# The opening of a four-layer graph attention kernel: both halves normalised and transposed together, head 0's exponents on all partitions

### What does this kernel compute?

```python
h = relu(layernorm(x))
Wh = h @ W                       # 2048 x 128
s1 = Wh @ a1; s2 = Wh @ a2
e = leaky_relu(s1[:, None] + s2[None, :], 0.2)
att = softmax(where(adj > 0, e, NEG), axis=-1)
hp = elu(att @ Wh)               # 2048 x 2048 times 2048 x 128
x = x + concat(hp of 8 heads) @ W_out + b_out
```

### What was edited?

Half 0 and half 1 get tiles of their own (`xn` and the still unused `rows`; four PSUM banks), so that both are normalised, then both transposed, then s2 of both formed. VectorE normalises 5 blocks of half 0 and 6 of half 1 (before: 4 and 4), ScalarE the other 3 and 2. The dummy matmuls become 20 and 4 (before: 16 and 14, and 4 behind each pair of transposes). s1 of head 0 is formed on all 128 partitions at once, its first product between the transpose of the maxima and their spread; the copying matmuls and the copies behind them go. s1 of all heads (four products) moves into unit 0, half 1 at step 0 and half 0 at step 4, with its exponents. The differences d of all heads are one instruction instead of eight. ScalarE casts 4 instead of 6 adjacency blocks ahead of the exponents. The small load a0 is issued ahead of W0t.

```diff
-    WARM_START = (16, 14)
+    WARM_START = (20, 4)
+    FIRST_SPLIT = (5, 6)
...
-        s1_banks = [acc[:, 0, 0, :], acc[:, 0, 1, :], acc[:, 1, 0, :], acc[:, 1, 1, :]]
+        s1_banks = [acc[:, 1, 0, :], acc[:, 1, 1, :]]
+        first_banks = [side[:, 0, :], side[:, 1, :], acc[:, 0, 0, :], acc[:, 0, 1, :]]
+        first_xn = [xn, rows[:, 0, :, :]]
...
+            sp.dma_start(a0_sb[:, :, :], a0).then_inc(w0t_in, 16)
             sp.dma_start(W0t[:, :, :], w0_t.rearrange("h d f -> d h f")).then_inc(w0t_in, 16)
-            sp.dma_start(a0_sb[:, :, :], a0).then_inc(w0t_in, 16)
...
+            def transpose_first(c):
+
+                for r in range(2 * c, 2 * c + 2):
+                    pe.wait_ge(norm_dve, c + 1)
+                    if r % 2:
+                        pe.wait_ge(norm_act, c + 1)
+                    for k in range(4):
+                        last = nc.tensor.transpose(first_banks[r][:, k * P:(k + 1) * P],
+                                                   first_xn[c][:, (r % 2) * 4 + k, :], ident[:, :])
+                    last.then_inc(hT_psum, 1)
...
                 nc.tensor.transpose(score_bank[0:heads, CT:CT + P], cmax[:, 0:heads], ident[:, :]).then_inc(cmaxT_psum, 1)
+                if meanwhile is not None:
+                    meanwhile()
                 pe.wait_ge(c_row_ready, n + 1)
...
+            wa_head = wa0[:, 0, 0:1].to_broadcast([P, P])
             for c in range(2):
-                transpose_normed(0, c)
+                transpose_first(c)
+            pe.wait_ge(wa_ready, 1)
+            for c in range(2):
+                pe.wait_ge(hT_ready, 2 * c + 2)
                 s2_of_heads(c)
-            spread_max(0, H)
-            s1(0, wa1, s1_banks[0])
-            s1(1, wa1, s1_banks[1])
+            spread_max(0, H, lambda: s1(0, wa_head, s1_banks[0]))
+            s1(1, wa_head, s1_banks[1])
             pe.wait_ge(w0_in, 16)
             project(0, 0, W0[:, 0, :])
-            for k in range(2):
-                pe.wait_ge(rho_ready, k + 1)
-                nc.tensor.matmul(s1_banks[k], ident[0:H, 0:1].to_broadcast([H, P]), rho_rows[:, k * 512:(k + 1) * 512],
-                                 start=True, stop=True).then_inc(rho_psum, 1)
             project(0, 1, W0[:, 0, :])
-            unit(0, 0, 0, ((0, lambda: (s1(2, wa1, s1_banks[2]), s1(3, wa1, s1_banks[3]))),) + rest_of_wh(0, W0[:, 0, :]) + (
+
+            def rows_of_heads(c):
+                pe.wait_ge(r_ready, 4 - 2 * c)
+                for k in range(2):
+                    s1(2 * c + k, wa1, s1_banks[k])
+
+            unit(0, 0, 0, ((0, lambda: rows_of_heads(1)), (4, lambda: rows_of_heads(0))) + rest_of_wh(0, W0[:, 0, :]) + (
...
+            def first_relu_transposed():
+                act.wait_ge(rstd_ready, 1)
+                for c in range(2):
+                    for k in range(FIRST_SPLIT[c], NK):
+                        at = c * NK + k
+                        last = nc.scalar.activation(first_xn[c][:, k, :], X[:, at, :], ACT.Identity, bias=nwt[:, 3, at:at + 1],
+                                                    scale=nwt[:, 0, at:at + 1])
+                    last.then_inc(norm_act, 1)
+                for r in range(4):
+                    act.wait_ge(hT_psum, r + 1)
+                    nc.scalar.activation(hT[:, r * 512:(r + 1) * 512], first_banks[r], ACT.Relu,
+                                         accum_out=hsum[:, r:r + 1]).then_inc(hT_ready, 1)
...
-            cast(0, 6)
+            cast(0, 4)
             factors(0, H)
-            rho_exp(0, 0, H)
+            rho_exp(0, 0, 1)
...
+                if heads > 1:
+                    last = nc.vector.tensor_tensor(d_all[:, :, :], s2, c_rep[:, 0:heads].rearrange("p (h t) -> p h t", t=1)
+                                                   .to_broadcast([P, heads, NT]), ALU.subtract)
...
+            def r_of_first_head():
+                for k in range(2):
+                    dve.wait_ge(s1_psum, k + 1)
+                    nc.vector.tensor_scalar(rho[:, k * 512:(k + 1) * 512], s1_banks[k], c_rep[:, 0:1], 0.0,
+                                            ALU.add, ALU.max).then_inc(r_ready, 1)
...
-            for k in range(2):
-                dve.wait_ge(rho_psum, k + 1)
-                last = nc.vector.tensor_copy(rho[:, k * 512:(k + 1) * 512], s1_banks[k])
-            link(last)
+            dve.wait_ge(rho_ready, 2)
...
-            unit(0, 0, rho_and_adj(0, 0, True), ((3, lambda: r_rows(0, 1, H)), (4, lambda: mean(0, 1)), (8, add_bias)))
+            unit(0, 0, rho_and_adj(0, 0, True), ((3, lambda: r_rows_of_heads(1)), (4, lambda: mean(0, 1)), (6, lambda: r_rows_of_heads(0)), (8, add_bias)))
```

More of the change, by code:

```diff
@@ L130, in gat_stack @@
         rho_ready = sem("rho_ready")
-        rho_psum = sem("rho_psum")
         rho_stored = sem("rho_stored")
@@ L205, in load_rho @@
                                rho_dram[bass.ds(h, 1), c * CH:(c + 1) * CH].to_broadcast([P, CH])).then_inc(rho_in[c], 16)
-            for c in range(2):
-                pool.wait_ge(rho_ready, 2 * c + 2)
+            for i, c in enumerate((1, 0)):
+                pool.wait_ge(rho_ready, 2 * i + 4)
                 pool.dma_start(rho_dram[:, c * CH:(c + 1) * CH], rho_rows[:, c * CH:(c + 1) * CH]).then_inc(rho_stored, 16)
-                pool.wait_ge(rho_stored, 16 * c + 16)
+                pool.wait_ge(rho_stored, 16 * i + 16)
                 if c == 1:
@@ L227, in transpose_normed @@
                     last.then_inc(hT_psum, 1)
-                if first_norm(n) or c == 1:
-                    keep_warm(WARM_SHORT, idle_first if first_norm(n) else idle)
+                if c == 1:
+                    keep_warm(WARM_SHORT, idle)
                 pe.wait_ge(hT_ready, n * 4 + 2 * c + 2)
@@ L263, in project, with spread_max @@
                 last.then_inc(wh_psum, 1)
-            def spread_max(n, heads):
+            def spread_max(n, heads, meanwhile=None):
                 pe.wait_ge(cmax_ready, n + 1)
                 nc.tensor.transpose(score_bank[0:heads, CT:CT + P], cmax[:, 0:heads], ident[:, :]).then_inc(cmaxT_psum, 1)
+                if meanwhile is not None:
+                    meanwhile()
                 pe.wait_ge(c_row_ready, n + 1)
@@ L381, in _ @@
             pe.wait_ge(waL_ready, 1)
-            pe.wait_ge(r_ready, 4)
+            pe.wait_ge(r_ready, 6)
             with pe.Fori(0, H - 1) as h:
@@ L411, in _ @@
                 late_scores(l + 2, wa1, w)
-                unit(2 * l + U2, 0, l + (H + 1), ((7, lambda: mean_rows(l + 2, w[:, 0:D], 1, r_ready, l * 4 + 12)),),
+                unit(2 * l + U2, 0, l + (H + 1), ((7, lambda: mean_rows(l + 2, w[:, 0:D], 1, r_ready, l * 4 + 14)),),
                      later=l + 2)
@@ L445, in factors, with rho_exp @@
                 nc.scalar.activation(v_out, d_in, ACT.Exp, scale=ALPHA).then_inc(tv_ready, 1)
-            def rho_exp(n, c, heads):
+            def rho_exp(count, c, heads):
                 r_buf = rho_rows if heads > 1 else rho
                 for k in range(2 * c, 2 * c + 2):
-                    act.wait_ge(r_ready, n * 4 + k + 1)
+                    act.wait_ge(r_ready, count + k % 2 + 1)
                     nc.scalar.activation(r_buf[:, k * 512:(k + 1) * 512], r_buf[:, k * 512:(k + 1) * 512], ACT.Exp,
@@ L481, in copy_early @@
                 for k in range(2):
-                    act.wait_ge(s1_psum, n * 4 + k + 1)
+                    act.wait_ge(s1_psum, n * 4 + k + 3)
                     nc.scalar.activation(rho[:, k * 512:(k + 1) * 512], side[:, k, :], ACT.Copy).then_inc(s1_copied, 1)
@@ L533, in _ @@
                                  ACT.Copy).then_inc(wa_ready, 1)
-            relu_transposed(0, 0)
-            relu_transposed(0, 1)
-            cast(0, 6)
+            first_relu_transposed()
+            cast(0, 4)
             factors(0, H)
-            rho_exp(0, 0, H)
+            rho_exp(0, 0, 1)
             act.wait_ge(tv_ready, 2)
@@ L541, in _ @@
             act.wait_ge(tv_ready, 3)
-            scale_v(0, lambda g: (cast(6 + 3 * g, 9 + 3 * g), g == 1 and rho_exp(0, 1, H)))
+            scale_v(0, lambda g: (cast(4 + 3 * g, 7 + 3 * g), g == 1 and rho_exp(2, 1, H), g == 2 and rho_exp(4, 0, H)))
             copy_mean(1, H)
             take_mean(mean_w[:, 0:D], 1)
-            cast(18, 24)
+            cast(16, 24)
             act.wait_ge(waL_psum, 1)
@@ L568, in start_layer @@
                 factors(n, 1)
-                rho_exp(n, 0, 1)
+                rho_exp(n * 4 + 2, 0, 1)
                 act.wait_ge(wh_copied, 2 * n)
@@ L572, in start_layer @@
                 scale_v_later(n, range(4))
-                rho_exp(n, 1, 1)
+                rho_exp(n * 4 + 4, 1, 1)
             start_layer(1, H + 4)
@@ L628, in norm @@
                 for c in halves:
-                    if c == 1 or not first_norm(n):
+                    if not first_norm(n):
                         dve.wait_ge(hT_psum, n * 4 + 2 * c)
-                    for k in range(4):
```

(43 more changed lines are left out.)

### What does the profiler show before the change?

The page is one execution under the profiler, slowest core; times in us unless marked ns, Lnnn a source line. Parts: engine busy times, 40 slices in busy tenths (PEclk is TensorE's granted clock), DMA queues, the critical chain, the costliest instruction groups (busy, mean ns, idle before and its releaser), DMA issues. The chain is left out here.

```text
span 812.6 us, 16635 instructions
## 1 busy us (share of the span) xinstructions
PE 786.3 (97%) x6786; PEld 767.1 (94%) x6786; DVE 618.8 (76%) x1069; ACT 236.2 (29%) x637; POOL 16.1 (2%) x34
## 2 busy tenths in 40 slices
PE   8999999999999999999999999999899989998995
PEld 8699999999999999999999999999699979987995
DVE  4595987787777967978778777795599569966994
ACT  2966221140231122112114023113430162135212
POOL 3000000000000000000000000000000000000000
PEclk8899999999999999999999999999999999999998
DMA  9686000000000000000000000000000000000000
GB/s 282 216 290 249 27 1 27 26 0 26 26 0 26 0 26 26 0 26 0 26 26 0 26 25 0 0 1 2 0 2 1 2 1 1 2 1 0 0 26 26
DMA packets 13709, 29.26 MB, mean 36 GB/s; under 512 B 1264, under 2 KB 7408, under 8 KB 13680
## 3 DMA queue, kind: packets, MB, share of 16 engines
q1 hardware_dynamic: 10992, 19.93, 7.4%
q0 software_dynamic: 2688, 8.92, 3.2%
HBM read 27.73 MB, written 1.11 MB: 35 GB/s over the span
## 5 line engine op out<-in xcount | busy, mean ns | idle before, releaser
L316 PE MATMUL acc<-V,probs 128*128 128x129 f32 x5632 | 641.4, 275 | 5.2 <-DVE probs L690 5.2
L316 PEld LDWEIGHTS acc<-V,probs 128*128 128x128 f32 x5632 | 635.1, 192 | 9.3 <-DVE probs L690 4.9
L690 DVE SCALAR_TENSOR_TENSOR probs<-rho,t_now,adjT 128x1024 f32<-128x1024 f32 x352 | 432.4, 1279 | 36.3 <-PE acc L316 29.9
L730 DVE TENSOR_TENSOR X<-X,side 128x512 f32<-128x512 f32 x32 | 22.0, 688 | 84.1 <-PE side L337 84.1
L509 ACT ACTIVATE fill<-mean_now,empty 128x128 f32<-128x128 f32 x160 | 48.9, 394 | 108.8 <-DVE den L703 108.8
L522 ACT ACTIVATE hpT<-side 128x512 f32<-128x512 f32 x32 | 17.4, 594 | 130.3 <-PE side L330 130.3
L516 ACT ACTIVATE rows<-rows 128x512 f32<-128x512 f32 x44 | 27.8, 631 | 94.3 <-DVE rows L712 69.5
L712 DVE SCALAR_TENSOR_TENSOR rows<-acc,den,fill 128x128 f32<-128x128 f32 x160 | 43.2, 342 | 4.5 <-ACT fill L509 4.1
L460 ACT ACTIVATE V<-side,v_now 128x128 f32<-128x128 f32 x128 | 36.1, 364 | 0.0
L261 PE MATMUL side<-W,hT 128*128 (+1 forms) x256 | 34.8, 280 | 0.0
L458 ACT ACTIVATE V<-v_now 128x4 f32<-128x4 f32 x32 | 6.7, 209 | 95.7 <-PE side L261 95.7
(11 more groups left out here) (105 smaller groups left out, 291.6 us busy)
## 6 DMA issues: line engine op xcount, KB each, us to landing
stage<-in_adj_t_dram SPq DMA_DIRECT2D x32, 512.0 KB, 7.1
rho<-rho_dram POOLq DMA_DIRECT2D x15, 512.0 KB, 3.8
X<-in_x_dram SPq DMA_DIRECT2D x2, 512.0 KB, 4.5
out_dram<-X SPq DMA_DIRECT2D x2, 512.0 KB, 3.2
W0t<-in_W_t_dram SPq DMA_DIRECT2D x1, 512.0 KB, 7.1
W<-in_L_gnn_W_heads_dram SPq DMA_DIRECT2D x1, 512.0 KB, 7.3
Wout<-in_L_gnn_W_out_dram POOLq DMA_DIRECT2D x1, 512.0 KB, 9.2
WL<-in_L_gnn_W_dram POOLq DMA_DIRECT2D x2, 64.0 KB, 5.4
```

The lines of the kernel that those rows point to most:

```text
L316: last = nc.tensor.matmul(group(c, k), probs[:, j % RING, k * P:(k + 1) * P], V[:, j, :], start=(j == 0 and k % PER_BANK == 0), stop=(j == ...
L690: nc.vector.scalar_tensor_tensor(probs[:, j % RING, :], rho[:, c * CH:(c + 1) * CH], t_now[:, j:j + 1], adjT[:, j, c * CH:(c + 1) * CH], A ...
L730: nc.vector.tensor_tensor(at, at, side[:, b, :].rearrange("p (k d) -> p k d", k=4), ALU.add).then_inc(x_added, 1)
```

### What were the times without the change?

| | us |
|---|---|
| median of 3 runs (lowest to highest) | 812.53 (810.85 to 816.41) |
| span of the profiled execution | 812.6 |
| busy PE (TensorE matmul) | 786.3 (97%) |
| busy PEld (TensorE weight load) | 767.1 (94%) |
| busy DVE (VectorE) | 618.8 (76%) |
| busy ACT (ScalarE) | 236.2 (29%) |
| busy POOL (GpSimd) | 16.1 (2%) |

### What was predicted before the run?

TensorE was taken to bound the kernel, almost without a pause from the first accumulating matmul on. The terms 6 + 2 - 1.9, about 6 us off 812.5, gave 806.3 us, between 802.5 and 810.5.

### What happened to the run time?

The kernel needs nearly the same time, 0.47% less.

The kernel took 810.14 us (median of 8 runs, 807.51 to 815.44) against 813.82 us of the kernel before (8 runs, 810.85 to 816.41): a ratio of 0.9953, with a 95% interval of 0.9934 to 0.9972. That is 3.8 us, between 2.3 and 5.4. The change made the kernel faster, by under 1%.

The account below looks back on a forecast made before the run.

Parts of the forecast that it names:

- This step: Opening: VectorE ends the first half's four blocks at 12.91 us, then waits 6.07 us because dummy matmuls hold TensorE until 18.06.
- its sum: Whole kernel: 6 us from s2's earlier end, plus 2 up to the first accumulation, minus 1.9 in unit 0, about 6 us.
- The step that was mis-sized: Opening, both halves apart: VectorE's blocks end at about 14.9 us, s2 ends near 19.7, a gain of about 6 us.
- The 5.5 us: Opening, from 20.09 us on: time taken by four transposes' groups, four ReLUs and the second s2 behind them.
- its strongest rival: Opening and unit 0: fewer dummies halve TensorE's clock, costing some 6 us in transposes and s2, another 2.6; near 815 us.
- The 2.6 us: First steps of unit 0: what TensorE's clock, fallen to half, would add there, beside some 6 us in transposes and s2.
- The second step that failed: From the first accumulating matmul on, TensorE hardly pauses, so the opening's savings or costs pass to the end nearly one for one.
- the 1.88 us that unit 0 pays: Unit 0 on TensorE: four s1 products instead of two, 1.88 us more.
- the forecast 2: Between s2 and first accumulation: copies, their matmuls and seven of eight small subtractions go; net gain about 2 us.
- the 1 reckoned: Between s2 and first accumulation: one s1 product ahead of the spread of the maxima delays it by about 1 us.

### Why the prediction had the direction and half the reasons, and forecast too much

The forecast was 6.2 us off 812.5, to 806.3, between 802.5 and 810.5. Measured were 3.8 us (2.3 to 5.4) and 810.14 us, at the upper end of that range; the profiled executions differ by 5.1. The forecast started from the 812.5 us of three runs, where eight runs gave 813.82.

The main cause of the gain, as the traces have it: TensorE had been held by its own dummy matmuls in the opening, until 18.06 us, although VectorE had its four blocks of the first half normalised at 12.91 and ScalarE its four at 14.98. This step was right, though it looked at VectorE's blocks alone. With the dummies and the order of two loads changed alone, the kernel before became 2.6 us faster (ratio 0.9968, 0.9948 to 0.9988). In its trace the dummies took 1.73 us instead of 4.98, s2 of both halves ended 4.11 us earlier (4.81 with the whole change), and the matmuls that form the later layers' attention vectors, near the end of unit 0, stood at 61.64 us beside 61.40 of the whole change and 66.89 before; this trace is of the quickest of ten runs, and 1.62 us of its lead come from a higher clock in the matmuls ahead of the dummies. With everything but these two put in, 1.5 us remained (ratio 0.9982, 0.9967 to 0.9998). That each part gains is shown; their shares are not, as the two intervals overlap. The prediction put the gain down to the halves with tiles of their own; most of what its sum counted there also comes without them.

The step that was mis-sized: s2's end near 19.7 us, a gain of about 6 us. It ended at 20.80 us, a gain of 4.81. Part of the miss is in the sum: 14.9 us for VectorE's last block and 5.5 us behind it make 20.4, not 19.7. The 5.5 us, read in the kernel before from 20.09 to 25.61 us, held not four groups of transposes and four ReLUs but two of each, the first half's s2 and ScalarE's normalising of the second half; that 5.70 us then lay behind VectorE's end at 15.10 us is in part luck. The other part is the clock. With only four dummies TensorE paused from 12.07 to 13.61 us, its granted clock between 13 and 16 us was 0.56 (full until 13 us), and the transposes took 1.97 and 1.72 us. With ten dummies, which fill that pause, the clock stayed at 1.00 until 19 us, the transposes took 1.04 and 1.09 us and s2 ended at 19.34. All three kernels with four dummies show 1.90 to 1.97 us for the first eight passes, both with ten 1.04 to 1.06.

The prediction had named a fall of the clock to half as its strongest rival, priced at over 8 us: some 6 in transposes and s2, and 2.6 in the first steps of unit 0. It came, for about 1.5 us, since the s2 products behind it ran at nearly full speed again in this execution (3.87 us, 3.64 with ten dummies). The 2.6 us is the whole time of the first step in the kernel before (2.64 us) and not what a slow clock adds: at full clock that step still takes 2.02. The Trainium skill, TensorE: Matmul & The Clock Gate, What's actually happening, says that the gate has two states and is set by how busy the engine has lately been. On the states the traces agree: stretches that hold no change show 0.50 or 1.00, and those with one a value between, as the 0.56 here. On the second point they agree in part: with both halves together and the exponents as before, the clock stayed at 0.50 from 16 to 20 us although TensorE was busy all through.

The second step that failed: what the opening saves passes to the end nearly one for one. From the transposes at step 8 of unit 1 on it does, as 725.4 to 725.5 us lie between them and the end in the profiled executions of all seven kernels. Ahead of them it does so only as long as unit 1 gets its rows in time. ScalarE fills the rows of unit 0 behind the last of 32 adjacency casts, which wait for their transfers, and where TensorE comes too early its transposes stand 8.07 us behind the start of the filling. In the kernel before this chain was ready 0.17 us ahead of need. The change moved the filling by 5.06 us, from 78.97 to 73.91; so of 5.49 us gained at the end of unit 0, 0.26 were lost there. Why the filling moved by that much stays open: ScalarE's first casts start at 17.72 instead of 23.50 us, but with both halves together and the exponents as before they started at 17.67 and the filling only at 77.19. With everything but the dummies and the load order put in, 1.10 of 4.24 us were lost at the same place.

Had the opening been as quick as forecast, the surplus would have gone the same way: with ten dummies unit 0 ended another 1.97 us earlier, and TensorE waited 1.95 us at that place, for the same span within 0.1 us. With the filling moved ahead of the last six casts this wait vanished (transposes 20.32 us behind the later layers' vectors, as before the change) and the kernel took 808.40 us, 6.0 us under the kernel before (ratio 0.9926, 0.9902 to 0.9949). The Trainium skill, Perfetto Trace Analysis, Optimization Strategy, advises to find the gaps on the engine in question and what each of them waits for. With ten dummies TensorE had one such gap between 40 and 90 us, that of 1.95 us, and it led over VectorE's rows to ScalarE's filling.

Of the other terms, the 1.88 us that unit 0 pays for the s1 products moved into it was right. From s2's end to the first accumulation 10.06 us became 7.99, a gain of 2.07 for the forecast 2, and this agreement is in part luck: with the dummies and the load order alone, and the exponents as before, the same stretch took 8.80 us, with its four s1 products at full clock (1.88 us instead of 3.36). As the clocks of the two stretches differ, the 0.81 us between them is no measure of the exponents either. The s1 product placed ahead of the spread of the maxima does delay it: VectorE waited 1.95 us for the spread instead of 0.64, which is 1.3 us for the 1 reckoned. A small term was missed: the first step of unit 0 ran in 2.02 us at full clock instead of 2.64. The first accumulating matmul came 6.88 us earlier (28.79 instead of 35.67); 6.88 - 1.88 + 0.62 is 5.62, near the 5.49 us seen at the end of unit 0.

What stays open: how much the load order, the separate tiles and the exponents on all partitions are worth, each alone. The intervals of the kernels that differ by the last two overlap, and no kernel differs by the load order alone.

### What carries over to other kernels?

Before more work is overlapped in a prologue, look at which wait ends last in it: here dummy matmuls, meant to keep the clock up, stood in the way of the real ones. Here 14 of them held TensorE past the arrival of its data, four left a pause and slow transposes, and ten filled it and ended about where the data arrived. A gain at the start of a long run of one busy engine reaches the end only as far as everything that is fed beside it has slack or moves along: find the first place downstream where another engine's chain is just in time (here 0.17 us), and move that chain too. Work that is put in program order behind a long series of transfers inherits the end of that series.

### What did the runs show of the hardware?

The granted clock of the opening is not the same in each execution of the same instructions: with the same opening of ten dummies the 32 passes of s2 took 3.64 us in one profile and 4.73 in another, and with four dummies 3.87 us in one kernel and 6.83 in another that had the same work up to there, where the clock stayed at 0.50 although TensorE was busy in all of 16 to 20 us. A pause does not settle it either: with four dummies a pause of 1.54 us was followed by transposes at half clock, and ahead of the products of `a0` a pause of 2.00 us was followed by 0.50 in the kernel before, one of 2.48 us by 1.00 in the whole change with the old dummies. Since all seven profiled executions take 725.4 to 725.5 us from the transposes of unit 1 on, their spans parted ahead of that point. Over whole runs the mean clock and the time go together: the kernel before took 812.6 us at a mean clock of 0.994 and 818.7 at 0.984, a spread larger than the effect that was measured.
